# An adaLN block with attention and channel mix: k in three F32R products, and a new order of r, h2T and GpSimd's last addition

## The diff under test

k of batches 0 to 5 is computed from `wkT_hi, wkT_lo, xkT_hi, xkT_lo` in three F32R products in place of one F32 product. ScalarE makes the high parts, GpSimd the low ones. r of a batch moves from behind k to behind the next step's scores, and its tanh with it; h2T moves from before the transpose of the maxima to behind it. GpSimd's addition into `ys` waits for the maxima of the step after.

```diff
@@ GpSimd @@
+            def low_part_of_xk(b):
+                pool.wait_ge(act_xkT_hi, b + 1)
+                at_least(pool, pe_k, b)
+                pool.tensor_tensor(xkT_lo[:], xkT[:], xkT_hi[:].bitcast(F32), ALU.subtract).then_inc(pool_xkT_lo, 1)
+
             for t in STEPS:
                 if t == 0:
                     mix_columns()
+                if t == 1:
+                    pool.wait_ge(act_wT, 1)
+                    pool.wait_ge(act_wkT_hi, 1)
+                    pool.tensor_tensor(wkT_lo[:], wkT, wkT_hi[:].bitcast(F32), ALU.subtract).then_inc(pool_wkT_lo, 1)
                 if is_mixed(t - 2):
                     gated_wv(t - 2)
+                if is_mixed(t - 3):
+
+                    pool.wait_ge(dve_nmx, t + 1)
+                    add_mix(t - 3)
...
-                if is_mixed(t - 2):
-                    add_mix(t - 2)
+                if t == LAST:
+                    add_mix(LAST - 2)
+                if in_parts(t - 1):
+                    low_part_of_xk(t - 1)
@@ ScalarE @@
+                if is_mixed(t - 2) and t < LAST:
+                    tanh(t - 2, slice(0, S), C[:])
                 if 0 < t + 1 < B:
                     act.wait_ge(pe_xnT, t + 3)
                     act.wait_ge(pe_fT, t + 2)
...
+                if in_parts(t - 1):
+                    act.wait_ge(dve_xk, t)
+                    at_least(act, pe_k, t - 1)
+                    act.copy(xkT_hi[:], xkT[:]).then_inc(act_xkT_hi, 1)
                 if 0 < t + 1 < B:
                     act.wait_ge(pe_fT, t + 3)
...
+                    act.copy(wkT_hi[:], C[:, P:2 * P]).then_inc(act_wkT_hi, 1)
...
-                if is_mixed(t - 1):
+                if t >= LAST - 1:
                     tanh(t - 1, slice(0, S), C[:])
@@ VectorE, mixed_tokens @@
                 at_least(dve, pe_k, min(n, LAST))
+                at_least(dve, pool_xkT_lo, min(n, LAST - 1))
@@ TensorE @@
             def k_of(b):
-                pe.wait_ge(dve_xk, b + 1)
-                if b + 2 < B:
-                    pe.wait_ge(act_fT_hi, b + 4)
-                pe.matmul(k_bank(b)[:], wkT, xkT[:], start=True, stop=True).then_inc(pe_k, 1)
+                if not in_parts(b):
+                    pe.wait_ge(dve_xk, b + 1)
+                    pe.matmul(k_bank(b)[:], wkT, xkT[:], start=True, stop=True).then_inc(pe_k, 1)
+                    return
+                pe.wait_ge(act_xkT_hi, b + 1)
+                if b == 0:
+                    pe.wait_ge(pool_wkT_lo, 1)
+                pe.wait_ge(act_fT_hi, b + 4)
+                pe.matmul(k_bank(b)[:], wkT_hi[:], xkT_hi[:], start=True, stop=False)
+                pe.matmul(k_bank(b)[:], wkT_lo[:], xkT_hi[:], start=False, stop=False)
+                pe.wait_ge(pool_xkT_lo, b + 1)
+                pe.matmul(k_bank(b)[:], wkT_hi[:], xkT_lo[:], start=False, stop=True).then_inc(pe_k, 1)
...
+                if is_mixed(t - 2):
+                    r_of(t - 2)
                 if 0 < t:
                     pe.wait_ge(act_xn, t + 1)
                     pe.wait_ge(dve_x1, NT * t)
...
-                if is_mixed(t - 1) and t > 1:
-                    h2T_of(t - 1)
                 if 0 < t:
                     pe.wait_ge(dve_x1, NT * t)
                     pe.wait_ge(dve_nmx, t + 1)
                     pe.transpose(O[0][:, 0:P].bitcast(F32R), nmx[:], ident_r[:]).then_inc(pe_nmx, 1)
-                if t == 1:
-                    h2T_of(0)
+                if is_mixed(t - 1):
+                    h2T_of(t - 1)
...
                 if is_mixed(t - 1):
                     k_of(t - 1)
+                if t == LAST - 1:
                     r_of(t - 1)
```

More of the change, by code:

```diff
@@ L117, in adaln_attention_channelmix_kernel @@
         xkT = sb("xkT", [P, S])
+        xkT_hi = sb("xkT_hi", [P, S], F32R)
+        xkT_lo = sb("xkT_lo", [P, S], F32R)
+        wkT_hi = sb("wkT_hi", [P, D], F32R)
+        wkT_lo = sb("wkT_lo", [P, D], F32R)
         xrT = sb("xrT", [P, S])
@@ L158, in adaln_attention_channelmix_kernel @@
         pe_h2T_for_r = sem("pe_h2T_for_r")
+        act_wkT_hi, pool_wkT_lo, act_xkT_hi, pool_xkT_lo = (
+            sem(n) for n in ("act_wkT_hi", "pool_wkT_lo", "act_xkT_hi", "pool_xkT_lo"))
         act_xn2, pe_h2T, act_u, dve_xk, dve_xr, pool_one_less, pool_mix = (
@@ L194, in pv_bank, with in_parts @@
             return A if (b, h) == (LAST, 0) else O[h]
+        def in_parts(b):
+            return 0 <= b < LAST - 1
         def k_bank(b):
```

## The computation

```python
h = layernorm(x) * (1 + ca) + sa
f = h @ W + b
e = einsum('bsd,btd->bst', f, f) + clip(abs(i - j), 0, 10) * 0.01
x = x + ga * (softmax(e) @ f)

h = layernorm(x) * (1 + cb) + sb
prev = h shifted by one token
xr = mu_r * h + (1 - mu_r) * prev
xk = mu_k * h + (1 - mu_k) * prev
r = sigmoid(xr @ W_r.T)
k = xk @ W_k.T
x = x + gb * r * (square(relu(k)) @ W_v.T)
```

## The kernel as it stood

| what | value |
|---|---|
| time, median of 2 runs | 117.28 us (117.25 to 117.3) |
| profiled execution, its own time | 117.3 us |
| its span in the profile | 115.5 us |
| granted TensorE clock | 9 tenths or more in every slice |
| busy: PE, DVE, ACT, POOL | 94%, 78%, 73%, 49% |
| chain that ended last | PE 87%, DVE 5%, issue 2%, ACT 2%, POOL 1% |
| one middle step (45.83 to 58.10 us) | 12.27 us; busy PE 12.22, DVE 10.17, ACT 10.33, POOL 7.05 us |

### Profiler output for the unedited kernel

The page is one execution under the profiler, slowest core; times in us unless marked ns, Lnnn a source line. Parts: engine busy times, 40 slices in busy tenths (PEclk is TensorE's granted clock), DMA queues, the critical chain, the costliest instruction groups (busy, mean ns, idle before and its releaser), DMA issues.

```text
span 115.5 us, 2294 instructions
## 1 busy us (share of the span) xinstructions
PE 108.6 (94%) x695; PEld 87.7 (76%) x695; DVE 90.2 (78%) x331; ACT 84.8 (73%) x171; POOL 56.9 (49%) x128
## 2 busy tenths in 40 slices
PE   4989999998999999999999999999999999899980
PEld 4656669885978698878888788869786988786960
DVE  4796984889669977897969976996698578978672
ACT  3456579558987897789797879789778747843870
POOL 5514068721684198508960598039830684143340
PEclk9999999999999999999999999999999999999999
DMA  2860089400000003000300020000200030021006
GB/s 82 255 164 0 33 336 314 100 0 0 3 0 0 0 9 91 0 3 0 91 6 0 0 77 14 0 6 6 85 3 0 0 99 0 0 60 31 0 0 182
DMA packets 9963, 5.91 MB, mean 51 GB/s; under 512 B 848, under 2 KB 9696, under 8 KB 9952
## 3 DMA queue, kind: packets, MB, share of 16 engines
q1 hardware_dynamic: 9792, 5.65, 16.7%
q10 hardware_dynamic: 160, 0.14, 0.4%
HBM read 3.68 MB, written 2.11 MB: 50 GB/s over the span
## 4 chain that ended last, share of the span: by engine, by line
PE 87%; DVE 5%; issue 2%; ACT 2%; POOL 1%; POOLq 0%; DVEq 0%
PE pv L918 22%; PE scores L858 7%; PE scores L853 7%; PE bank_a L790 6%; PE scores L859 6%; PE pv L727 6%; PE bank_c L727 5%; PE bank_a L776 4%; PE bank_a L725 3%; PE pv L725 3%; PE bank_c L725 2%; PE bank_a L826 2%; PE scores L904 2%; PE bank_c L720 2%; PE pv L826 2%
## 5 line engine op out<-in xcount | busy, mean ns | idle before, releaser
L918 PEld LDWEIGHTS pv<-ftok,pT 128*128 128x128 f32 x224 | 26.0, 191 | 3.8 <-issue 3.7
L918 PE MATMUL pv<-ftok,pT 128*128 128x129 f32 x224 | 26.5, 276 | 0.0
L583 DVE CUSTOM_DVE_ANT_0 scores<-scores,bias 128x512 f32<-128x512 f32 x32 | 21.3, 715 | 6.6 <-PE scores L859 6.6
L342 ACT ACTIVATE xn<-xs,sh,rstd 128x128 f32<-128x128 f32 x56 | 23.9, 498 | 2.4 <-POOL sh L263 2.2
L261 POOL TENSOR_TENSOR rstd<-ve,neg_half 128x2 f32<-128x2 f32 (+1 forms) x21 | 16.9, 805 | 1.7
L258 POOL TENSOR_SCALAR ve<-mv 128x2 f32<-128x2 f32 (+1 forms) x21 | 4.0, 192 | 26.3 <-DVE mv L493 25.2
L357 ACT ACTIVATE pT<-scores 128x512 f32<-128x512 f32 x28 | 14.5, 603 | 1.7 <-PE scores L904 1.7
L487 DVE BATCH_NORM_STATS2 st<-xs 128x6 f32<-128x128 f32 x64 | 14.8, 282 | 1.0 <-DMA xs<-in_L_attn_x_dram 0.5
L853 PE MATMUL scores<-fT_hi 128*128 128x512 f32 x32 | 13.2, 412 | 0.0
L306 POOL TENSOR_TENSOR ys<-xs,gv 128x512 f32<-128x512 f32 x7 | 8.9, 1278 | 8.2 <-DVE gv L537 8.2
L858 PE MATMUL scores<-fT_hi,fT_lo 128*128 128x512 f32 x32 | 12.6, 394 | 0.0
(11 more groups left out here) (132 smaller groups left out, 210.4 us busy)
## 6 DMA issues: line engine op xcount, KB each, us to landing
xs<-in_L_attn_x_dram SPq DMA_DIRECT2D x7, 256.0 KB, 5.6
out_dram<-ys SPq DMA_DIRECT2D x7, 256.0 KB, 2.3
gates<-gate_dram SPq DMA_DIRECT2D x1, 896.0 KB, 4.7
xs<-in_L_attn_x_dram SPq DMA_DIRECT2D x2, 128.0 KB, 2.4
wm<-in_L_wmod_dram SPq DMA_DIRECT2D x1, 256.0 KB, 3.0
out_dram<-ys SPq DMA_DIRECT2D x2, 128.0 KB, 2.1
wm<-in_L_wmod_dram ACTq DMA_DIRECT2D x1, 128.0 KB, 2.8
wa<-in_L_attn_W_dram SPq DMA_DIRECT2D x1, 64.0 KB, 2.6
```

Of the source, the lines that this page charges most:

```text
L342: ins = act.activation(dst[:, j], xs[:, b, j], ACT.Identity, scale=rs[:, j:j + 1], bias=sh[:, j:j + 1])
L583: dve.tensor_tensor_reduce(E[i][:], E[i][:], bias[:, (NT - 1 - i) * P:(NT - 1 - i) * P + S], 1.0, LOWEST, ALU.add, ALU.max, mx[:, i:i + 1] ...
L918: mm = pe.matmul(O[h][:, j * (D + 1):(j + 1) * (D + 1)], pT[:, k, blk(2 * h + j)], ftok[:, k], start=(k == 0 and j == 0), stop=(k == NT - ...
```

## Timing with the edit

The kernel now needs 0.61% more time.

The changed kernel takes 118.31 us (median of 31 runs), the kernel before beside it 117.49 us (median of 30). The ratio is 1.0061, with a 95% interval of 1.004 to 1.0082: slower by 0.5 to 1.0 us.

The account below looks back on a forecast made before the run. The prediction took TensorE's matmuls as the limit of the 12.27 us middle step, with a nearly equal loop over GpSimd and ScalarE beside it. 117.28 us less 1.0 us from k gave 116.3 us, range 115.6 to 118.0 us.

Parts of the forecast that it names:

- TensorE as the limit, k in 0.69 us: Middle steps: TensorE's matmuls bound the 12.27 us step; three F32R products at 0.23 us make k 0.69 us, not 0.86.
- Each of six batches gives back 0.17 us, 1.0 us in all.: Batches 0 to 5: the shorter k saves 0.17 us each, 1.0 us in all; TensorE's step becomes 12.10 us.
- The circle over GpSimd and ScalarE: Loop from fT_lo through sh, xn2, tanh, hT, fT_hi and copy to fT_lo: 12.40 us, 12.0 if idle time closes.
- Moving r and h2T only reorders matmuls: On TensorE: moving r and h2T changes only the order of matmuls; their work stays, with no gain counted.
- The way to the other side: Hand-overs lengthen the loop to 12.6 us, 0.3 us over today in six steps, ending at 119.2 us; slower: chance 0.09.

## Review

### Why the prediction was wrong

**The main cause.** The gain of the shorter k is lost to a late fT_lo. The three products of k need a high and a low part of xk, and both are made ahead of the next batch's fT_lo: the copy (0.5 us) on ScalarE ahead of fT and fT_hi, the subtraction (1.27 us) on GpSimd ahead of fT_lo. fT_lo comes late: in the step from 1 to 2 it starts 5.13 us after the shift products, against 4.55 us in the kernel before and 4.55 us again with the copy behind fT_hi and the low part left out. With it come late on GpSimd the two chains to `sh` (the shifts of the second LayerNorm), on ScalarE xn2, the tanh and hT, and on TensorE h2T, which has to wait until the tanh has read `bank_c`, and v, which waits for hT. With k back in one F32 product and all moves kept, the ratio to the kernel before went from 1.0061 to 0.9993. With the low part left out and nothing else the ratio was still 1.0024; with the copy behind fT_hi as well it was 0.9924, though every engine did the same work in both; from the first scores to the end these two took 104.19 and 102.67 us. The late fT_lo is thus the cause of what is lost between the first scores and the end. It does not account for the whole measured loss: some 0.5 us of it, on average, lies outside the span (2.3 us in the changed kernel, 1.8 us in the kernel before), and no run shows its cause. Taking the subtraction out of its way is not enough, since the copy holds it nearly as long; the copy alone behind, with the subtraction kept, was not tried.

**TensorE as the limit, k in 0.69 us.** Right in size: k takes 0.70 us on the chain, against 0.86. The Trainium skill ("FP8 and Floating Point Precision", "TensorE Precision Notes") describes true FP32 as four passes through the array; the trace agrees roughly, with 0.86 us for the F32 product against 0.23 us for one F32R product, a factor of 3.7.

**"Each of six batches gives back 0.17 us, 1.0 us in all."** This step failed, in two ways. In the middle steps the 0.16 us that k gives back are taken again by h2T, 0.63 us and 0.04 us of issue against 0.47 us where k is one F32 product; the middle step is 12.15 us with the split and without it. And six steps were counted as alike. In the step from 1 to 2 the first scores wait for fT_lo, and it takes 12.84 us against 12.43; in the last step h2T follows the scores at once and waits for xn2, 11.90 us against 11.47. These two losses, 0.84 us together, outweigh the 0.46 us that the four middle steps gain.

**The circle over GpSimd and ScalarE.** The prediction named it, from fT_lo over `sh`, xn2, the tanh and the copy back to fT_lo, sized it at 12.40 us, and expected its idle time to close to 12.0 us, under the 12.10 us that it gave TensorE's step. It held the step at 12.15 us. Whatever repeats once a step is 12.15 us from start to start; that it is the circle which sets this length is shown by the run with the copy behind and the low part left out, whose middle step fell to 11.96 to 12.01 us. That is also what TensorE's work alone leaves: 12.27 us less 0.16 us for k and 0.12 us for the moves. The order of engines was right. The circle's sum had no term for GpSimd's subtraction, which stands between the copy and fT_lo and ended last of the ways to it (68.29 us, against 68.11 us for fT_hi). And it left out that the circle runs over TensorE too: the tanh holds `bank_c`, h2T waits for it (it starts 0.14 to 0.15 us after the tanh ends in the changed kernel, with the moves alone, and with the copy behind), v waits for hT behind the tanh, and u and the exponentials wait for h2T. So a late tanh stops TensorE at once, which the sum had no term for.

**"Moving r and h2T only reorders matmuls."** Too low: the trace shows a gain. With the moves alone the middle step falls from 12.27 to 12.15 us, because the transpose of the maxima, 0.25 us by itself on the chain, now runs into those of h2T: with the issue the two take 0.53 us instead of 0.75, of which v gives 0.10 back (1.10 us instead of 1.00). In the kernel before these rows of the chain were:

```profile
61.73 0.44 PE bank_c L725 x4
62.17 0.06 issue
62.23 0.25 PE pv L893
62.48 1.00 PE pv L727 x8
```

From the first scores to the end it is 103.43 us, against 104.06 and 104.11 us in two profiles of the kernel before. The timed ratio of 0.9993 (0.9958 to 1.0027) doesn't resolve it, nor does the median span, 115.7 us with the moves alone and in the kernel before. So all the gain that the middle steps show in the changed kernel is the moves', none is the split's.

**The way to the other side.** The strongest risk named was a circle of 12.6 us in six steps, ending at 119.2 us. The circle did not lengthen the four middle steps, which fell to 12.15 us; its lateness cost 0.41 and 0.43 us at the two edges, which the prediction did not treat apart.

The Trainium skill ("Perfetto Trace Analysis", "Identifying the Most-Contended Engine") advises to optimize the engine with the highest occupancy first. By busy time TensorE was that engine, with 94%; the same page of the Trainium skill judges TensorE's headroom by other measures, the busy share of its weight loads among them. That share was 76% in the kernel before, beside VectorE's 78%. In the changed kernel 0.16 us less of TensorE's work per step brought nothing, since ScalarE with 76% and GpSimd with 56% closed the circle; it came through only with the copy behind and the low part left out.

**What stays open.** From the first scores to the end the traces give 104.42 us against 104.06 and 104.11, some 0.3 us more, and the median span is 0.3 us longer, while the timed ratio says 0.5 to 1.0 us. The rest lies outside the span: 1.7 to 1.9 us in all runs of the kernel before, 1.8 to 3.0 us in those of the changed kernel. It reached 2.1 us with the low part left out, 2.9 us with three products for batches 0 to 4 and 3.0 us with the copy behind, and stayed at 1.8 to 1.9 us with the moves alone and with three products for batches 1 to 4. So it goes with the split of batch 0; no run shows what makes it.

### What to carry to other kernels

Before work is moved off the busiest engine, follow the new helper operations round the whole step, over every queue in which something stands behind them and every buffer that they hold, and compare that circle with the step. Do the same by itself for the first and the last step: there a late hand-over can stop the busiest engine though the middle steps show no loss, and two edges can eat what four middle steps gain. Where two causes end within 0.2 us of each other, taking away one alone shows little (12.15 to 12.10 us a middle step here); they have to go together. And compare the spans of many runs with their times before a loss is put down to what a trace shows.

### What the runs showed that was not expected

The place of one 0.5 us copy, used six times on an engine that is busy 76% of the span, moved the ratio from 1.0024 to 0.9924; from the first scores to the end it is 1.52 us (104.19 to 102.67 us). The time gains less than that, since the part outside the span grew from 1.9 to 2.4 us on average.

The start of the kernel, up to the first scores, took 9.18 and 9.68 us in two profiles of the same unchanged kernel, a spread as large as what the four middle steps gain together (0.46 us).
